# The sort's column one-hots from one comparison for eight columns, read by TensorE with elements eight apart

## What was changed

Passes 1 and 2 make the one-hots of 288 columns for eight columns with one comparison of 128 x 2,304 elements, in two buffers, with the eight columns interleaved. TensorE reads each column's one-hot as its moving operand with elements eight apart (16 bytes). The comparison of each column and its semaphore go away in these passes; the wait is now for the bunch of eight. Pass 0 is as before.

```diff
+        spreads = [cut(RR, 1152 * i, 1152).bitcast(F16).rearrange("p (k c) -> p k c", c=BUNCH) for i in range(3)]
+        which_col, of_col = spreads[0], spreads[1:3]
+        col16 = cut(RR, 3456, C2 // 2).bitcast(F16)
...
                 for c in some:
-                    pe.wait_ge(perm_ready, n * C2 + c + 1)
-                    if n > 0:
+                    if n == 0:
+                        pe.wait_ge(perm_ready, c + 1)
+                    else:
                         pe.wait_ge(place_ready, (n - 1) * (C2 // BUNCH) + c // BUNCH + 1)
...
-                    mm(B[6][:, 0:C2], by_dst, rhs[c % RING], start=(c == 0), stop=(c == C2 - 1), skip_group_check=True)
-                    mm(B[7][:, 0:C2], by_src, rhs[c % RING], start=(c == 0), stop=(c == C2 - 1),
+                    to_col = rhs[c % RING] if n == 0 else of_col[bunch][:, :, c % BUNCH]
+                    mm(B[6][:, 0:C2], by_dst, to_col, start=(c == 0), stop=(c == C2 - 1), skip_group_check=True)
+                    mm(B[7][:, 0:C2], by_src, to_col, start=(c == 0), stop=(c == C2 - 1),
                        skip_group_check=True).then_inc(perm_used, 1)
...
                     v.go(cp(place16, K0[:, 0:C2]))
+                    v.go(cp(col16, K1[:, 0:C2]))
...
                     ve.wait_ge(perm_used, RING + n * C2 + BUNCH * (b - 1))
+                v.go(tt(of_col[e % 2], which_col, col16[:, some].unsqueeze(1).to_broadcast([P, C2, BUNCH]), ALU.is_equal))
                 v.go(tt(of_dst[e % 2], of_edge[e % 2], over(dst16), ALU.mult))
...
-            def spread(n, c):
-                ve.wait_ge(perm_used, n * C2 + c + 1)
-                ts(rhs[c % RING], iota[:, 0:C2], K1[:, c:c + 1], None, ALU.is_equal).then_inc(perm_ready, 1)
...
+            v(cp(which_col, iota[:, 0:C2].unsqueeze(2).to_broadcast([P, C2, BUNCH])))
             v(cp(which, iota[:, 0:P].unsqueeze(2).to_broadcast([P, P, BUNCH])))
...
                         choose(n, (c + 6) // BUNCH)
-                    spread(n, c)
```

## The computation

```python
def _L0_gnn_ref(x, edge_row, edge_col, edge_weight, weight, gamma, beta):
    support = x @ _hamilton(weight)
    msgs = edge_weight[:, None] * support[edge_col]
    agg = jax.ops.segment_sum(msgs, edge_row, num_segments=n)
    ...
def _forward(x, edge_index, W_gat, att_src, att_dst, ...):
    e = jax.nn.leaky_relu(a_src[src] + a_dst[dst], negative_slope=0.2)
    e_max = jax.ops.segment_max(e, dst, num_segments=M)
    ee = jnp.exp(e - e_max[dst])
    denom = jax.ops.segment_sum(ee, dst, num_segments=M)
    alpha = ee / (denom[dst] + 1e-16)
    agg = jax.ops.segment_sum(h[src] * alpha[:, :, None], dst, num_segments=M)
    ...
```

## Where the time went without the edit

| | |
|---|---|
| time, median of 3 runs (lowest, highest) | 1953.0 us (1945.01, 1958.33) |
| the profiled execution | 1951.67 us, span 1949.9 us |
| busy, share of the span | PE 70%, PEld 46%, DVE 59%, ACT 26%, POOL 60% |
| 700 to 940 us (pass 1): PE, DVE, ACT, POOL busy | 187.41, 173.37, 94.03, 185.21 us of 240 |
| 970 to 1225 us (pass 2): PE, DVE, ACT, POOL busy | 199.43, 188.43, 98.38, 197.11 us of 255 |
| granted clock of TensorE in these two | 0.96 and 0.94 of full speed |

### Its profile

The page is one execution under the profiler, slowest core; times in us unless marked ns, Lnnn a source line. Parts: engine busy times, 40 slices in busy tenths (PEclk is TensorE's granted clock), DMA queues, the critical chain, the costliest instruction groups (busy, mean ns, idle before and its releaser), DMA issues.

```text
span 1949.9 us, 22348 instructions
## 1 busy us (share of the span) xinstructions
PE 1361.2 (70%) x5773; PEld 900.6 (46%) x5773; DVE 1157.2 (59%) x3491; ACT 506.8 (26%) x1006; POOL 1176.1 (60%) x1176
## 2 busy tenths in 40 slices
PE   0006891999993577777677887727999999950088
PEld 0004640666663255555355555426566666640044
DVE  1985548888893676777677777175423222259133
ACT  0003421222210343333333333133223222220021
POOL 1057777777777677777877777300777777730600
PEclk9999965999997589999689999765999999975555
DMA  4000200000000333333333333800122122110911
GB/s 119 12 1 21 93 1 2 3 3 3 3 2 2 88 99 96 100 100 98 88 99 96 100 98 97 114 27 7 32 48 48 42 53 47 43 32 9 304 56 44
DMA packets 95457, 113.64 MB, mean 58 GB/s; under 512 B 37920, under 2 KB 78594, under 8 KB 95234
## 3 DMA queue, kind: packets, MB, share of 16 engines
q0 software_dynamic: 44976, 70.13, 14.9%
q1 hardware_dynamic: 41322, 40.97, 6.4%
q10 hardware_dynamic: 9064, 1.43, 0.4%
HBM read 87.31 MB, written 25.13 MB: 58 GB/s over the span
## 4 chain that ended last, share of the span: by engine, by line
POOL 42%; issue 20%; PE 16%; DMA 12%; DVE 6%; ACT 2%; SPq 1%; DVEq 1%; POOLq 0%; ACTq 0%
POOL recs L478 20%; POOL RR L497 14%; DMA RT<-table,POSI 10%; PE bank L832 8%; POOL RT L488 6%; ACT RT L603 2%; PE bank L952 1%; PE bank L951 1%; POOL RR L505 1%; PE bank L953 1%; DVE RR L989 1%; PE bank L800 1%; DMA RQ<-in_edge_weight 1%; DVE RT L1016 1%; PE bank L801 1%
## 5 line engine op out<-in xcount | busy, mean ns | idle before, releaser
L488 POOL DMA_INDIRECT RT<-table,POSI x440 | 466.8, 1061 | 140.8 <-issue 76.5
L478 POOL DMA_INDIRECT recs<-RS,POSI x392 | 398.5, 1017 | 227.3 <-issue 124.2
L832 PE MATMUL bank<-RT 128*128 128x256 f32 x880 | 328.5, 462 | 176.3 <-ACT RT L603 88.5
L497 POOL DMA_INDIRECT RR<-table,SRCSI x288 | 272.5, 946 | 211.9 <-DMA table<-RS 120.9
L603 ACT ACTIVATE RT<-RR,RS 128x128 f32<-128x128 f16 x440 | 230.1, 525 | 370.2 <-PE bank L832 363.7
L832 PEld LDWEIGHTS bank<-RT 128*128 128x128 f32 x880 | 151.7, 213 | 284.7 <-ACT RT L603 188.6
L1413 DVE TENSOR_SCALAR RT<-iota,KI 128x128 f16<-128x128 f16 x288 | 75.0, 269 | 231.0 <-PE bank L890 231.0
L898 PE MATMUL bank<-XN,RQ 128*128 (+2 forms) x448 | 192.9, 571 | 0.3
L911 PE MATMUL bank<-RQ,RT 128*128 128x256 f32 x800 | 177.6, 381 | 0.0
L800 PE MATMUL bank<-RR 128*128 128x288 f16 x576 | 161.9, 296 | 9.4 <-DVE RR L1296 8.6
L1296 DVE TENSOR_SCALAR RR<-iota,K 128x288 f16<-128x288 f16 x576 | 148.7, 298 | 30.8 <-PE bank L801 23.8
(11 more groups left out here) (346 smaller groups left out, 1976.8 us busy)
## 6 DMA issues: line engine op xcount, KB each, us to landing
RT<-table,POSI POOLq DMA_INDIRECT x440, 2.8
recs<-RS,POSI POOLq DMA_INDIRECT x392, 2.1
y_dram<-ring_n SPq DMA_DIRECT2D x24, 256.0 KB
y_dram<-ring_t SPq DMA_DIRECT2D x24, 256.0 KB, 2.2
RR<-table,SRCSI POOLq DMA_INDIRECT x288, 2.4
RQ<-in_L_ffn_W SPq DMA_DIRECT2D x2, 2048.0 KB, 12.1
RQ<-y_dram SPq DMA_DIRECT2D x8, 512.0 KB, 7.5
RR<-y_dram POOLq DMA_DIRECT2D x8, 512.0 KB, 7.8
```

The costliest lines, as they stand in the source:

```text
L478: gp.indirect_dma_start(recs, at_index(POSI, c), REC[:, c, :], None).then_inc(scattered[h], 16)
L488: gp.indirect_dma_start(ROWS[j % 16], None, table1, at_index(POSI, j)).then_inc(slot[j % 16], 16)
L497: gp.indirect_dma_start(G[:, c, :], None, table2, at_index(SRCSI, c)).then_inc(rows2_in[h], 16)
L832: mm(B[j // 2 % 4][:, 0:D], SW[j % 8], ROWS[j % 16], start=(j % 2 == 0), stop=(j % 2 == 1)).then_inc(seg_done, 1)
```

## A guess before measuring

GpSimd was taken to bound the chunk loop: its 352 column steps unchanged, two small VectorE preparations added, perhaps a few microseconds less contention, giving 1952 us, range 1930 to 2005.

## Timing with the edit

New time over old: 1.1992, so slower.

The change made the kernel slower: 2315.3 us (median of 4 runs, 2300.41 to 2330.8) against 1949.01 us (median of 4), a ratio of 1.1992 with a 95% interval of 1.1757 to 1.2226. The ratio leaves out those runs of the kernel before that took over 1.5% longer than its fastest; the two medians alone give 1.188. My likeliest case was 1952 us and my range ended at 2005 us.

The account below looks back on a forecast made before the run.

Parts of the forecast that it names:

- My likeliest case: Whole kernel: 1952 us, within 1% of before given 0.51, faster by over 1% 0.14.
- What bounds the kernel before, and what VectorE's relief is worth: Chunk loop: GpSimd sets 1.35 us a step; 60 us of VectorE time goes, nearly nothing of it reaching the end.
- perhaps a few microseconds less contention: Chunk loop: a small gain beside GpSimd's 352 unchanged column steps and two small added preparations of VectorE.
- I take the moving operand to be read nearly as fast: TensorE's column products: strided moving reads near full speed, inferred from 0.06 us for 128 strided weight rows.
- The way to the other side: Column products: strided moving reads take twice as long, step 1.41 us, end near 1977 us; slower by over 1%: 0.35.
- the margin: TensorE's step in the chunk loop: 1.02 us, 0.33 us under GpSimd's, so each product may grow by 0.10 us.

## Looking back

### Why the prediction was wrong

**The main cause.** In passes 1 and 2 of the sort each step of the loop holds one gather by GpSimd, one chunk product of TensorE and, in the mean, 3.27 products with one-hots of 288 columns. TensorE reads the one-hot of 288 columns with elements 16 bytes apart, and each product then takes 0.51 us in place of 0.12 us. It takes that at the full clock too: with every eighth column alone strided in the kernel before, the strided products took 0.50 and 0.51 us at a granted clock of 1.00, beside 0.12 us for the others. TensorE's step so went from 1.02 us, hidden behind GpSimd's 1.34 us, to 2.51 us, and the 352 steps of the two passes took 880 us in place of 477 us. GpSimd, which had set the pace, then idled 479.2 us for chunk products. With elements two apart in place of eight, and the same wide comparison for eight columns, a product took 0.13 us and the loop ended 9 us after that of the kernel before, where the change made it end 378 us later.

**What bounds the kernel before, and what VectorE's relief is worth: right.** I had said that GpSimd's gather and its 0.30 us set the step and that VectorE's time would hardly reach the end. With the same wide comparison but elements two apart, products took 0.13 us and the kernel 1948.85 us, against 1946.59 us: VectorE was relieved and nothing came of it. I had also expected perhaps a few microseconds less contention; the gathers became longer instead, 1.07 us in pass 1 for 1.03 us.

**The step that failed: "I take the moving operand to be read nearly as fast".** This put the cost of the change's strided read of the moving operand at almost nothing. I had put load and streaming of one product, whose weights already lay eight apart, at 0.18 us, taken 0.12 us off, and read the remaining 0.06 us as 128 strided weight rows at full speed; from that I carried over to the moving operand. Both halves failed. The 0.18 us lie between the starts of two products, at 1110.86 and 1111.04 us, and the load did not come behind the first product's streaming but beside it, as its own row shows first; the two rows below it are the loads for the products of line 800, in pass 0 with rows side by side and in passes 1 and 2 with rows eight apart (count, busy us, mean ns):

```profile
1110.90 0.17 PEld L801 LDWEIGHTS bank<-RR 128*128 128x128 f16 x1
...
L800 PEld LDWEIGHTS bank<-RR,RT 128*128 128x128 f16 x288 | 28.2, 98 | 23.4 <-DVE RR L1238 13.3 <-issue 4.1
...
L800 PEld LDWEIGHTS bank<-RR 128*128 128x128 f16 x576 | 83.5, 145 | 28.6 <-DVE RR L1296 17.7
```

So in the kernel before that load took 0.17 us and not 0.06 us, and a load took 98 ns with rows side by side and 145 ns with rows eight apart. That signal stood in the trace of before. And a load of 0.14 us goes on beside a product in flight, with products still 0.12 us apart in that kernel, while a slow moving read hides behind nothing. The measured price of the moving read was 1.78 ns a column, some 4.2 times the 0.42 ns of side by side.

**The way to the other side was right in kind, its price too small.** I had said that each product may grow by 0.10 us before TensorE sets the pace, that twice the time would mean 1977 us, 25 us more, and three times 2060 us. With elements four apart in place of eight each product grew by 0.13 us and TensorE was busy 228.23 of 240 us, yet GpSimd still set the pace, with its 0.30 us of idle time ahead of a gather unchanged. So the margin was a little too small: I had taken 0.51 us from the chunk product to the first product and 0.24 us to the next chunk product out of a step in which TensorE waited, and where products followed at once 0.45 us and one product's time were enough. That the loop ended 24 us later there, as I had it for twice the time, is luck: the gathers grew by 0.07 us each. The 2060 us for three times were a wrong sum. 1.02 + 3.3 x 0.24 us make 1.81 us a step, 0.47 us above GpSimd's, which over 352 steps is 166 us, so some 2118 us. Eight apart added 0.39 us, beyond what I had priced at all; by the same sum that makes 2.31 us a step, where 2.51 us were measured.

**What I had no term for: the clock.** In both kernels it was low when the columns of pass 1 began, 0.68 in the 10 us up to 700 us before and 0.50 after. Before, it was 1.00 in the next 20 us; after, it stayed at 0.50 through both passes, although TensorE was marked busy for all of 340 us of the first. It rose when the strided products ended, at 1134.8 us, and TensorE went on with chunk products alone; the stretch from 1140 us on (busy us and instructions by engine; the clock is the third number from the end):

```profile
1140.00:1144.00 4.00, 4.00 (x20) 3.54 (x19) 3.75 (x19) 4.00 (x10) 3.08 (x4) 1.00 0.32 98
```

With elements two and four apart it was 0.97 and 0.99 in pass 1, with one column in eight strided 0.98, so it is the slow products, one behind the other, that go with the low clock. It did cost something, through the chunk products, whose operands lie side by side: 0.83 us at the low clock, against 0.43 to 0.45 us where a chunk product followed at once at the full clock. By these rows I estimate 0.39 us a step, some 140 us in 352 steps, of the loop's 378 us. The strided products alone would still have made a step of 0.43 + 3.27 x 0.51 = 2.10 us. Both figures are estimates. What in the strided reading held the clock down no run here tells.

The Trainium skill ("SBUF — State Buffer", section "Door 1: The DMA port swizzle") says that SBUF is read in lines of 16 bytes, that two hits in a line are needed to hide the access, and that 8 elements of bf16 are a stride without cost. The trace agrees that the price of a stride goes by how far the read steps (some 9 bytes a ns at two, four and eight elements apart). It disagrees on what is free, for fp16, which is as wide: eight apart costs 0.51 us for 0.12, and four apart, with two hits in a line, still 0.25 us.

### What to carry to other kernels

Interleaving tiles so that one wide instruction makes eight of them moves the stride to whoever reads them. Price that at the reader before anything is saved at the writer: here 288 moving elements of 2 bytes took their span in bytes over 9 bytes a ns, or 0.12 us if that is more, so a distance of two elements was nearly free (0.13 us), four cost twice (0.25 us) and eight four times as much (0.51 us). A hidden weight load with a stride says nothing on the moving operand; compare the durations of loads with and without the stride, and ask behind what each read hides.

### What the runs showed of the hardware

A gather by GpSimd is held up by a wide comparison on VectorE that starts beside it. With elements two apart:

```profile
802.02 1.36 DVE L1300 TENSOR_TENSOR RR<-RR 128x2304 f16<-128x2304 f16 x1
...
802.15 2.04 POOL L493 DMA_INDIRECT RT<-table,POSI  x1 [0.30 <-PE bank L839]
```

This gather took 2.04 us beside the comparison of 1.36 us, and with elements side by side one took 2.96 us beside a comparison of 2.56 us; most others took 0.95 us. What counts is which began first. Each of these two gathers ended 0.8 us after the comparison did, and so did, in the traces of elements one, two, four and eight apart, 263 of the 266 gathers that began during a wide comparison, however early or late in it. Of those that began ahead of it most kept their 0.95 us. The Trainium skill ("GPSIMD Engine Reference", section "Specifications") says that GpSimd shares its interface to SBUF with VectorE, with contention where VectorE has two inputs in SBUF; these numbers agree.

The end of the kernel, behind the loop, took 662.5 to 696.1 us in the six profiled executions of this case, with code that is the same in all. In the profile of before the last 100 us went at a granted clock of 0.50 from end to end:

```profile
1849.90:1949.90 100.00, 84.37 (x175) 44.87 (x175) 37.11 (x93) 20.17 (x60) 0.00 (x0) 0.50 0.17 58
```

In the profile of after the same 175 matmuls of the last 100 us, at 0.70 in the mean, were done with less:

```profile
2198.70:2298.70 100.00, 52.18 (x175) 29.53 (x175) 42.20 (x103) 20.17 (x60) 24.53 (x28) 0.70 0.47 149
```

TensorE was busy 52.18 us in place of 84.37 us, 32 us less, and the whole stretch behind the loop was 29 us shorter. What lets the clock rise there in one execution and not in another no run here tells. A difference of 1% between whole times of single runs is no more than that, so the end of the loop is the better measure of what a change did in the loop.
